# The expert layer as one sequence of 128 tiles, with downs four tiles behind ups and part of the lo parts on GpSimd

### What does this kernel compute?

```python
def _moe(x, rw, rb, w1, b1, w2, b2):          # w1 (8,128,512), w2 (8,512,128)
    xf = x.reshape(T, D)
    router_weights = jax.nn.softmax(xf @ rw + rb, axis=-1)
    topw, topi = jax.lax.top_k(router_weights, K)          # K = 2
    topw = jax.nn.softmax(topw, axis=-1)
    combine = jnp.zeros((T, E), xf.dtype).at[jnp.arange(T)[:, None], topi].add(topw)
    h = jax.nn.gelu(jnp.einsum('td,edf->etf', xf, w1) + b1[:, None, :], approximate=False)
    eo = jnp.einsum('etf,efd->etd', h, w2) + b2[:, None, :]
    return jnp.einsum('etd,te->td', eo, combine).reshape(x.shape)
x = _layernorm(x + _moe(x, ...), ln3_g, ln3_b)
```

### Which lines change?

The expert layer has no loop any more: TensorE goes through tiles n = 0 to 127 with the down of tile n-4 behind the up of tile n, across chunk borders. The Gelu outputs have 8 slots in place of 4, the token parts and the routing weights two sets in place of one. The lo parts of 28 tiles (n % 4 == 3, without 3, 31, 59 and 87) go from VectorE to GpSimd. Routing of chunks 1 to 3 begins in the chunk before, its parts further apart. Norms of the next chunk, of the finished chunk and of the token parts get other tiles. In the last chunk the last expert is taken in two halves, each followed by its norm statistics, and VectorE scales and shifts the result in place of GpSimd. The diff is cut to its core:

```diff
+BEHIND, RING = 4, 8
+ROUTER, ROUTE0 = (None, 25, 53, 81), (None, 25, 53, 81)
+ROUTE1, ROUTE5 = (4, 32, 60, 88), (9, 37, 65, 93)
+TURN_COMBINE, ADD_BIAS = (14, 42, 70, 98), (19, 47, 75, 103)
+BY_POOL = [n for n in range(128) if n % 4 == 3 and n not in (3, 31, 59, 87)]
...
-                    wait(pe, S["split"], B["split"] + n + 1)
+                    by_pool = sum(x <= n for x in BY_POOL)
+                    if n in BY_POOL:
+                        pe.wait_ge(S["split_p"], B["split_p"] + by_pool)
+                    else:
+                        pe.wait_ge(S["split"], B["split"] + n + 1 - by_pool)
...
-                chunk(0, True)
-                with pe.Fori(1, NCHUNK - 1) as c:
-                    chunk(c, True)
-                chunk(NCHUNK - 1, False)
+                for n in range(NCHUNK * L.tiles + BEHIND):
+                    if n < NCHUNK * L.tiles:
+                        tile(n)
+                    if n >= BEHIND:
+                        down(*divmod(n - BEHIND, L.tiles))
...
+                for n in range(NCHUNK * L.tiles):
+                    k = n % L.tiles
+                    act.wait_ge(S["up"], B["up"] + n + 1)
+                    if n >= RING:
+                        act.wait_ge(S["down"], B["down"] + n - RING + 1)
...
+                def finish_last(u):
+
+                    b = 2 * NCHUNK - 2 + u
+                    dve.wait_ge(fin["z"], b + 1)
...
+                    dve.tensor_tensor(final[:, u, :, :], final_z[:, u, :, :], row("out_g")[:, None, :].to_broadcast([P, 2, D]),
+                                      ALU.mult).then_inc(fin["scaled"], 1)
+                    dve.wait_ge(fin["scaled"], b + 3)
+                    dve.tensor_tensor(final[:, u, :, :], final[:, u, :, :],
+                                      row("out_b")[:, None, :].to_broadcast([P, 2, D]), ALU.add).then_inc(fin["done"], 1)
...
+                def tile(c, k):
+
+                    n, following, ended = L.tiles * c + k, c < NCHUNK - 1, c > 0
+                    if n not in BY_POOL:
                         split(c, k)
+                    if n in ROUTE5:
+                        routing(ROUTE5.index(n), 5)
+                    if k in (0, 4) and ended:
+                        take(c - 1, EXPERTS - 2 + k // 4)
+                    if (k % 4 == 0 and k > 8) or k == (9 if c == 0 else 8):
+                        take(c, k // 4 - 2)
+                    if n in ROUTE0:
+                        routing(ROUTE0.index(n), 0)
+                    for part in range(4):
+                        if n - part in ROUTE1:
+                            routing(ROUTE1.index(n - part), part + 1)
+                    if k in (1, 2) and following:
+                        norm_stats(B, 2 * c + 2 + k - 1, k - 1)
...
+                    if k in (6, 7) and following:
+                        wait(dve, S["x_based"], B["x_based"] + 2 * c + 1 + k - 6)
+                        norm_apply(B, 2 * c + 2 + k - 6, k - 6)
+                    if k in (9, 10) and ended:
+                        final_stats(c - 1, k - 9)
...
+                    if k in (18, 21) and ended:
+                        final_norms(c - 1, (k - 18) // 3)
...
+                take(NCHUNK - 1, EXPERTS - 2)
+                for b in range(2):
+                    take(NCHUNK - 1, EXPERTS - 1, b)
+                    norm_stats(Counter(), 2 * NCHUNK - 2 + b, b, sems=fin)
+                for b in range(2):
+                    final_norms(NCHUNK - 1, b)
+                    finish_last(b)
...
+                def lower(n):
+
+                    u, hi, lo = U_full[:, n % RING, :], U_parts[n % RING][:, 0:CHUNK], U_parts[n % RING][:, CHUNK:]
+                    pool.wait_ge(S["act"], B["act"] + n + 1)
+                    pool.tensor_tensor(lo, u, hi, ALU.subtract).then_inc(S["split_p"], 1)
+
+                route_exp(0, route[:, 1, :], route[:, 2, :], EXP1)
+                for n in range(3, NCHUNK * L.tiles, 4):
+                    c, k = divmod(n, L.tiles)
+                    if n in BY_POOL:
+                        lower(n)
+                    for t in range(NCHUNK):
+                        if ROUTE1[t] + 3 == n:
+                            route_exp(t, route_s[:, 4, :], route_s[:, 5, :], EXP2)
+                        if ROUTE0[t] == n - 2:
+                            route_exp(t, route[:, 1, :], route[:, 2, :], EXP1)
...
+                    if k in (27, 31) and c > 0:
+                        finish(c - 1, (k - 27) // 4)
```

More of the change, by code:

```diff
@@ L276, in counts @@
         if layer.experts > 1:
-            c.update(hT_part=2 * NCHUNK, u_hi=n // 4, split=n, chain=NCHUNK * layer.chain, routed=NCHUNK * 3, route_exp=NCHUNK * 2, logits=NCHUNK * 3)
+            c.update(hT_part=2 * NCHUNK, u_hi=n // 4, split=n - len(BY_POOL), split_p=len(BY_POOL), chain=NCHUNK * layer.chain, routed=NCHUNK * 3, route_exp=NCHUNK * 2, logits=NCHUNK * 3)
         return c
@@ L525, in build @@
         combine = sb("combine", [P, 4, EXPERTS])
-        combine_down = sb("combine_down", [P, 4, EXPERTS])
+        combine_down = sb("combine_down", [P, 2, 4, EXPERTS])
         combineT = sb("combineT", [EXPERTS, CHUNK])
@@ L555, in build @@
                for n in ("bn", "stats", "eps", "rstd", "z", "scaled", "done", "stored")}
-        h_parts = KBD[:, 0, 0:2 * CHUNK].rearrange("p (s k) -> p s k", s=2)
-        U_parts = E16[:, :, :].rearrange("p r (s k) -> p r s k", s=2)
+        h_parts = KBD[:, 0, 0:4 * CHUNK].rearrange("p (b s k) -> p b s k", b=2, s=2)
+        U_parts = (*(E16[:, i, :] for i in range(4)), *(KBD[:, 1, UNIT * i:UNIT * i + UNIT] for i in range(4)))
         up_parts = moe_up[:, :, :].rearrange("p e k -> p (e k)").bitcast(F16).rearrange("p (e k) -> p e k", e=EXPERTS)
@@ L563, in build @@
             .rearrange("p (e k) -> p e k", e=EXPERTS)
-        U_full = E[:, 2:4, :].rearrange("p r (s k) -> p (r s) k", s=2)
-        final_z = E[:, 0, 0:4 * D].rearrange("p (u t d) -> p u t d", u=2, t=2)
+        U_full = E[:, :, :].rearrange("p r (s k) -> p (r s) k", s=2)
+        final_z = V32[:, 0, :, :, :].rearrange("p t h c -> p (t h c)")[:, 0:4 * D].rearrange("p (u t d) -> p u t d", u=2, t=2)
         RDS = [RD, TP[1]]
@@ L1135, in up @@
                     hi, lo = up_parts[:, e, at:at + P], up_parts[:, e, FF + at:FF + at + P]
-                    pe.matmul(dst, hi, h_parts[:, 0, :], start=True, stop=False)
-                    pe.matmul(dst, hi, h_parts[:, 1, :], start=False, stop=False)
-                    pe.matmul(dst, lo, h_parts[:, 0, :], start=False, stop=True).then_inc(S["up"], 1)
+                    pe.matmul(dst, hi, h_parts[:, c % 2, 0, :], start=True, stop=False)
+                    pe.matmul(dst, hi, h_parts[:, c % 2, 1, :], start=False, stop=False)
+                    pe.matmul(dst, lo, h_parts[:, c % 2, 0, :], start=False, stop=True).then_inc(S["up"], 1)
                 def down(c, k):
                     n, e, first, final_ = L.tiles * c + k, k // 4, k % 4 == 0, k % 4 == 3
-                    wait(pe, S["split"], B["split"] + n + 1)
+                    by_pool = sum(x <= n for x in BY_POOL)
[3 more added lines that the diff above has]
+                        pe.wait_ge(S["split"], B["split"] + n + 1 - by_pool)
                     if isinstance(c, int) and (c, k) == (0, 0):
@@ L1153, in down @@
                         dst = TP[e % 2][:, P * i:P * i + P]
-                        u_hi, u_lo = (U_parts[:, k % 4, part, P * i:P * i + P] for part in range(2))
+                        u_hi, u_lo = (U_parts[n % RING][:, CHUNK * part + P * i:CHUNK * part + P * i + P] for part in range(2))
                         pe.matmul(dst, u_hi, hi, start=(first and i == 0), stop=False, skip_group_check=True)
@@ L1180, in expert_bias, with tile @@
                     last.then_inc(S["logits"], 1)
[L1182 to L1197, removed]
+                def tile(n):
+                    c, k = divmod(n, L.tiles)
+                    if n >= 2:
+                        up(c, k)
+                    if n in TURN_COMBINE:
+                        turn_combine(TURN_COMBINE.index(n))
+                    if n in ADD_BIAS:
+                        expert_bias(ADD_BIAS.index(n))
+                    if k == 12 and c < NCHUNK - 1:
+                        chunk_turn(L, B, c + 1)
+                    if n in ROUTER:
+                        router(ROUTER.index(n))
                 def head(c, k):
@@ L1502, in experts @@
                     act.wait_ge(S[s], B[s])
[L1504 to L1510, removed]
-                                              scale=1 / WEIGHT_SCALE)
[L1512 to L1518, removed]
+                for n in range(NCHUNK * L.tiles):
[3 more added lines that the diff above has]
+                        act.wait_ge(S["down"], B["down"] + n - RING + 1)
+                    bias = ff_bias[:, 12 + k:13 + k]
+                    last = act.activation(U_full[:, n % RING, :], banks[n % 4], ACT.Gelu, bias=bias, scale=1 / WEIGHT_SCALE)
```

(114 more changed lines are left out.)

### Where does the old version spend its time?

The page is one execution under the profiler, slowest core; times in us unless marked ns, Lnnn a source line. Parts: engine busy times, 40 slices in busy tenths (PEclk is TensorE's granted clock), DMA queues, the critical chain, the costliest instruction groups (busy, mean ns, idle before and its releaser), DMA issues.

```text
span 1029.5 us, 24069 instructions
## 1 busy us (share of the span) xinstructions
PE 861.6 (84%) x8576; PEld 523.3 (51%) x8576; DVE 744.1 (72%) x1616; ACT 627.8 (61%) x1551; POOL 521.6 (51%) x1045
## 2 busy tenths in 40 slices
PE   5888888855547779999988899998888888888895
PEld 2344444433325455546655555655555566565664
DVE  4788899788774655757466666767477788989886
ACT  0899999869872215543455466554555566666674
POOL 2688888866552326663345656565343222423312
PEclk9899999875557899999999899999999999999998
DMA  8500000000000000000000100000000000000000
GB/s 259 164 2 2 0 0 2 2 1 0 1 1 1 0 1 1 2 3 1 1 2 6 26 25 24 22 24 9 2 2 2 2 1 2 7 6 0 11 2 21
DMA packets 23573, 16.39 MB, mean 16 GB/s; under 512 B 8744, under 2 KB 20400, under 8 KB 23344
## 3 DMA queue, kind: packets, MB, share of 16 engines
q1 hardware_dynamic: 23472, 15.06, 5.1%
HBM read 10.85 MB, written 1.05 MB: 12 GB/s over the span
## 4 chain that ended last, share of the span: by engine, by line
PE 46%; DVE 21%; POOL 13%; issue 10%; ACT 7%; SPq 1%; DMA 1%; DVEq 0%; POOLq 0%; ACTq 0%
POOL sb_E L2283 10%; PE ps_context L791 5%; PE ps_context L794 3%; PE ps_scores L867 3%; ACT sb_E L1257 3%; DVE sb_E L1986 3%; DVE sb_inv_den L1801 3%; PE ps_scores L891 2%; PE ps_scores L744 2%; PE ps_scores L784 2%; PE ps_turned L1097 2%; DVE sb_neg_half L1769 2%; PE ps_turned L705 2%; PE ps_turned L1155 2%; PE ps_scores L1081 2%
## 5 line engine op out<-in xcount | busy, mean ns | idle before, releaser
L1257 ACT ACTIVATE sb_E<-ps_scores,sb_neg_max,sb_score_scale 128x256 f32<-128x256 f32 (+1 forms) x384 | 191.0, 513 | 20.5 <-DVE sb_neg_max L1562 14.5
L2283 POOL TENSOR_SCALAR sb_E<-sb_E,sb_inv_sum 128x256 f16<-128x256 f32 x256 | 124.5, 486 | 26.7 <-DVE sb_inv_sum L1598 7.2
L1510 ACT ACTIVATE sb_E<-ps_scores,sb_ff_bias 128x512 f32<-128x512 f32 x128 | 87.6, 688 | 66.6 <-PE ps_scores L1138 64.2
L1155 PE MATMUL ps_turned<-sb_moe_down,sb_E 128*128 128x128 f16 x512 | 92.6, 220 | 23.9 <-DVE sb_E L1986 23.7
L1986 DVE TENSOR_TENSOR sb_E<-sb_E 128x512 f16<-128x512 f32 x128 | 93.1, 745 | 23.4 <-ACT sb_E L1513 21.2
L1769 DVE TENSOR_REDUCE sb_neg_half<-ps_scores 128x16 f32<-128x1024 f32 x48 | 58.7, 1222 | 68.3 <-PE ps_scores L867 68.3
L1581 DVE TENSOR_REDUCE sb_neg_quad<-ps_scores 128x2 f32<-128x512 f32 (+1 forms) x96 | 64.4, 685 | 41.7 <-PE ps_scores L746 29.8
L2218 POOL TENSOR_SCALAR sb_veps<-sb_mv 128x2 f32<-128x2 f32 x72 | 17.4, 241 | 149.9 <-DVE sb_mv L1539 145.7
L1157 PE MATMUL ps_turned<-sb_moe_down,sb_E 128*128 128x128 f16 x512 | 92.1, 219 | 0.0
L1156 PE MATMUL ps_turned<-sb_moe_down,sb_E 128*128 128x128 f16 x512 | 92.1, 219 | 0.0
L1285 ACT ACTIVATE sb_E<-ps_scores 128x512 f32<-128x512 f32 x96 | 57.0, 598 | 48.3 <-PE ps_scores L786 47.1
(11 more groups left out here) (289 smaller groups left out, 2305.2 us busy)
## 6 DMA issues: line engine op xcount, KB each, us to landing
sb_moe_up<-in_moe_up SPq DMA_DIRECT2D x1, 2048.0 KB
sb_KS<-sb_qk_parts SPq DMA_DIRECT2D x96, 16.0 KB, 1.8
sb_QS<-sb_qk_parts SPq DMA_DIRECT2D x96, 16.0 KB, 1.8
sb_rows<-in_rows SPq DMA_DIRECT2D x1, 1216.0 KB, 8.0
out_x<-sb_raw_context SPq DMA_DIRECT2D x8, 128.0 KB, 1.8
sb_X<-in_x SPq DMA_DIRECT2D x1, 768.0 KB, 10.0
sb_square<-in_square SPq DMA_DIRECT2D x1, 768.0 KB, 10.8
sb_ctxT<-in_ctxT SPq DMA_DIRECT2D x1, 512.0 KB, 11.2
```

The costliest lines, as they stand in the source:

```text
L1155: pe.matmul(dst, u_hi, hi, start=(first and i == 0), stop=False, skip_group_check=True)
L1257: last = act.activation(E[:, ring, head], SC[t % 2][:, head], ACT.Exp, bias=neg_max[:, ring, h:h + 1], scale=scale, accum_out=row_sum[:, r ...
L1510: last = act.activation(U_full[:, k % 4, :], banks[k % 4], ACT.Gelu, bias=bias, scale=1 / WEIGHT_SCALE)
L2283: last = pool.tensor_scalar(E16[:, ring, SEQ * h:SEQ * h + SEQ], E[:, ring, SEQ * h:SEQ * h + SEQ], inv_sum[:, ring, h:h + 1], HALF, ALU.m ...
```

### What were the times without the change?

| what | value |
|---|---|
| time, median of three runs | 1035.2 us |
| profiled execution: its time, its span | 1031.33 us, 1029.5 us |
| expert layer, first and last Gelu start | 808.9 and 1016.8 us |
| PE, DVE, ACT, POOL busy in 840 to 866 us | 23.4, 20.8, 17.0, 5.8 us of 26 |
| the same in 866 to 892 us | 22.1, 22.7, 17.6, 7.8 us of 26 |
| the same in 1018 to 1029.5 us (the end) | 0.9, 6.3, 0.1, 4.7 us of 11.5 |
| granted TensorE clock, 807 to 1018 us | 1.00 |

### What did the forecast say?

TensorE was taken to bound the expert layer, 170 us of matmuls plus about 14 in 212, leaving about 28 to win; 20 gained there and net 1 at the end gave 1035.2 - 21 = 1014 us, range 1006 to 1025.

### Did it help?

Run time went down by 1.7%.

The changed kernel takes 1016.38 us (median of 4 runs, 1015.88 to 1020.12), the kernel before 1032.97 us in the same comparison: a ratio of 0.9834, with a 95% interval of 0.9801 to 0.9868, or about 17 us less. The profiled execution of after is the slowest of its four (1020.12 us, span 1018.2), so the traces show only 11.3 us of the gain.

| part | before | after | gained |
|---|---|---|---|
| up to the first up of the layer (code not touched) | 807.0 us | 809.8 us | -2.8 |
| first up to last up | 209.3 us | 196.6 us | 12.8 |
| last up to the end of the span | 13.1 us | 11.8 us | 1.3 |

What follows compares the result with a forecast made beforehand.

Steps and rivals of the forecast that it cites:

- main mechanism: Expert layer: TensorE sets the pace and VectorE's lo parts stop it, 21.4 us; four tiles of slack replace two.
- 20 of them in the expert layer: Expert layer: of about 28 us to win over TensorE's own work, 20 us gained after the waits left.
- 21 us less work for VectorE: Expert layer: 28 subtracts of 0.747 us move from VectorE to GpSimd, leaving VectorE about 160 us of work in 190.
- the prediction's worst case: Expert layer: shared memory access slows VectorE's 100 subtracts to 1.2 us, 45 us more, about 1045 us; slower overall given 0.05.
- 2 us at the start of the layer: Start of the expert layer: TensorE still waits 2 us there, left out of the gain.
- 1 to 2 us of waiting per chunk: Expert layer: VectorE's work, bunched in tiles 0 to 10 of a chunk, still leaves TensorE this wait.
- Net 1 us: Kernel's end: gain of 1 us after about 2.5 us given back against more downs and a longer lo part.
- GpSimd's last lo part: Kernel's end: the last lo part, now on GpSimd, takes 1.3 us longer.
- The halves and the shorter steps: Kernel's end: halves, and scale and shift on VectorE replacing two 0.72 us GpSimd steps per half, give back about 2.5 us.

### Why was the prediction nearly right, and which of its steps missed?

The forecast was 1014 us with a range of 1006 to 1025; measured were 1016.38. Its direction and its main mechanism held, and its size nearly. It forecast 21 us gained, 20 of them in the expert layer; measured were 16.6 us by the medians, and the layer gained 12.8 us in the traces. That the total came out within 3 us owes 2.2 us to luck: the forecast started from 1035.2 us, and the kernel before took 1032.97 in the comparison. Two of its steps missed, and a third did in part.

**The main cause: TensorE has four tiles of slack instead of two.** The prediction said that TensorE sets the pace and that its stops are waits for lo parts (the f16 remainders of the Gelu outputs), 21.4 us of them. This held. In the changed kernel these waits are 3.0 us. With downs put back to two tiles behind ups, and the takes (VectorE's additions of an expert's output to X) put back to where such a depth needs them, the kernel took 1026.49 us (ratio 0.9959 against 0.9834) and these waits were 15.4 us. That is 12.9 of the 17.1 us gained, give or take about 5; by the layer's length in the traces it is 8.2 us. With all lo parts on VectorE as well, the same step back from four to two is worth 15.6 us, or 9.8 by the layer's length. The 4 to 5 us that stay at a depth of two belong to the rest of the change, which was not taken apart further.

**Missed: 21 us less work for VectorE was counted as part of the relief.** With all lo parts put back on VectorE, the kernel took 1018.07 us, ratio 0.9796 (0.9729 to 0.9863), the same as with 28 of them on GpSimd. GpSimd's subtract is quicker than was forecast (1.16 us by the median, not 2), but VectorE's busy time in the layer fell by only 5.4 us (173.4 to 168.0) for 19.9 us of work taken away. Most of the rest, about 12 us, went back into VectorE operations held up beside GpSimd's: a routing step of 0.19 us took 0.92, and the subtracts left on VectorE 0.76 us in place of 0.71. So GpSimd's subtracts do slow VectorE's, as the prediction's worst case had it (100 subtracts at 1.2 us), but by about 12 us and not by the 45 that it priced. That these hold-ups are why the relief brought nothing is argued, not shown: with four tiles of slack VectorE was busy for only 173 of the layer's 193 us even with every lo part on it, so its load may not have mattered. The hold-ups agree with the Trainium skill, "SBUF - State Buffer", in the section "SBUF: two separate sides": GpSimd and VectorE share one pair of ports, and an operation of VectorE with two inputs in SBUF, or in a two-port mode, and one of GpSimd hold it exclusively, so that the later one waits until the first is through. The trace agrees: a 4-element multiply begun 0.31 us behind a GpSimd subtract ended with it, after 0.85 us.

**Missed: 2 us at the start of the layer.** The first 16 tiles took 28.4 us, against 27.4 before, where 16 tiles' matmuls alone need about 21, so that some 7 us were lost and not 2. The change put the next chunk's norms ahead of the first take and the routing two tiles later, so this take came 19.3 us after the first up in place of 15.6. TensorE stood 5.2 us for it, and the granted clock then fell to half (1.2 GHz) for 6.8 us, so that the next two tiles took 2.56 and 1.88 us in place of 1.32. The wait, in brackets, as TensorE's timeline has it:

```profile
830.36 0.27 PE L1164 MATMUL ps_turned<-sb_moe_down,sb_E 128*128 128x128 f16 x1 [5.24 <-DVE sb_X L2002]
```

That stretch of the trace, with one ahead of it and one behind (after the five busy times comes the granted clock):

```profile
823.00:828.40 5.40, 2.12 (x21) 1.39 (x19) 5.10 (x14) 2.55 (x5) 4.24 (x4) 1.00 0.00 2
828.60:835.20 6.60, 4.84 (x30) 3.41 (x31) 4.86 (x15) 0.69 (x1) 0.00 (x0) 0.50 0.01 2
835.60:840.00 4.40, 4.40 (x54) 3.31 (x52) 3.12 (x4) 3.81 (x7) 1.35 (x2) 1.00 0.00 0
```

VectorE was busy for 5.10 of the first 5.40 us, in which TensorE ran out of work, and then the clock was 0.50. With the norms moved behind that take, it came 1.7 us earlier, but the whole was not measurably faster (ratio 0.9802, interval 0.9731 to 0.9873). By the trace the queue in front of the first take is the cause; that an earlier routing would cure it is argued, not shown.

**Held in part: 1 to 2 us of waiting per chunk.** Tiles 16 to 31 ran with none, and in the three later chunks TensorE waited 2.2, 3.8 and 2.0 us. Besides lo parts it waited for the routing weights that it transposes (2.2 us in three waits) and for the next tokens (1.8 us once). Behind that last wait the clock was at half for 3.4 us, so that the third chunk lost 5.5 us against the 46 of TensorE's own work.

**The end: the net held, its terms did not.** Net 1 us was forecast, about 1.5 us lost against 2.5 given back, and the traces show 1.3 us (13.1 to 11.8 us behind the last up). Only 0.5 us were lost, as two more downs stand behind the last up (five in place of three) and not three more, and GpSimd's last lo part, which the forecast had 1.3 us longer, took 1.16 us and held TensorE up by less than 0.1 us. The halves and the shorter steps gave back 1.8 us.

### What carries over to other kernels?

Where one engine sets the pace and is stopped by another's bunches of work, first give it more items in flight: here two more tiles brought about three quarters of the gain by the ratios (12.9 of 17.1 us) and 8.2 of the layer's 12.8 us by the traces, and moving a ninth of VectorE's layer time to GpSimd brought nothing that could be measured. Count an offload to GpSimd by what VectorE's busy time really loses, not by the work taken away. And when the depth changes, move what frees the buffers with it: the same depth of two took 1044 us (ratio 1.0075) with takes one tile late and 1026 us (0.9959) with takes in place.

### What did the runs show of the hardware?

A VectorE operation with two inputs in SBUF that started beside a GpSimd subtract lasted until that ended or longer: 0.85 and 0.92 us for 4 and 32 elements per partition, in place of 0.16 and 0.19, and 1.52 to 1.64 us for five of the 512-element subtracts, in place of 0.71. A step of one input, a tensor_scalar on 4 elements, was held as well, for 1.12 us. Others passed: a reciprocal of one input in its usual 0.18 us, and takes, which read one input from PSUM, in their usual 0.34. GpSimd can be the one that waits: a subtract that began 0.02 us behind one of VectorE's took 1.69 us in place of 1.16.

```profile
936.04 1.69 POOL L2509 TENSOR_TENSOR sb_KBD<-sb_E,sb_KBD 128x512 f16<-128x512 f32 x1 [1.51 <-ACT sb_KBD L1519]
```

```profile
936.02 2.25 DVE L1992 TENSOR_TENSOR sb_KBD<-sb_E,sb_KBD 128x512 f16<-128x512 f32 x2
```

The layer's first up started at 807.0, 809.8, 811.4, 812.1, 813.3, 814.8, 805.1 and 811.8 us in eight traces, though the code of the layers ahead of it is the same. The time that the granted clock spent at half ahead of the layer goes roughly with that: 137 us where it started at 805.1, 147 at 807.0, 154 at 809.8 and 812.1, 157 at 811.4 and 811.8, 160 at 813.3 and 164 at 814.8. The last 115 us ahead of it alone do not tell: their mean clock was 0.99 at 805.1 and at 811.4 too, and 0.90 at 814.8. This scatter of some 5 us either way is as large as the smaller effects here, so these were read from the layer's own length in the traces, and the verdicts from the ratios.
